# A fused transformer block on one core: another order within the queues of the first stage

## The chip, the cores and the metric

The kernel runs on one core of a Trainium2 chip. The metric is the time on the device, in microseconds (us), of one execution; less is better. The engines of a core, TensorE (PE), VectorE (DVE), ScalarE (ACT), GpSimd (POOL) and SyncE (SP, which issues the DMAs here), each work through a queue of their own in order and wait for each other by semaphores.

## What is computed

The block takes 16 batches of 256 tokens with 256 features. Per batch: a layer norm, scaled and shifted by a modulation vector; attention with 16 heads of 16; a gated residual sum; a second modulated layer norm; a mixture of eight experts with 512 hidden features each, of which a top-p rule keeps some for each token; a second gated residual sum. Cut to what matters here:

```
h = layernorm(x) * (1 + ca) + sa
x = x + ga * attention(h)
h = layernorm(x) * (1 + cb) + sb
probs = softmax(h @ router_w.T)
w = top_p_weights(probs, 0.9)      # order the experts, sum, keep up to the first beyond 0.9
for e in range(8):
    out += (silu(h @ gate_w[e].T) * (h @ up_w[e].T)) @ down_w[e].T * w[:, e:e+1]
x = x + gb * out
```

## The kernel before

Every product is made in float16 by three passes: an operand is split into a high and a low half (`_h` and `_l`, or `_eh` and `_el` for the early experts' hidden pieces), and high times high, high times low and low times high are summed in PSUM. As a rule ACT makes the high half (a copy to float16) and POOL the low half (the difference); both follow the operation that makes the full value.

Stage one does, for all batches, everything but experts 2 to 7; stage two does those, for tokens 512 at a time. The change is in stage one alone.

Stage one is a software pipeline, one iteration n for each batch, from n = -1 to 19 (`run_stage_one`). n = -1 to 5 and 14 to 19 are written out, n = 6 to 13 are a hardware loop of four passes with two iterations each. In iteration n batch n is projected to Q, K and V; batches n-1 and n-2 are in the attention; batch n-3 (`b3`) has its second layer norm transposed, is routed and runs through expert 0 (and starts expert 1); batch n-4 (`b4`) ends expert 1. An iteration has eight slots. In slot s the engines handle one pair of heads' scores (L1238, PE), their row maxima (L973, DVE), the transposed scores of another pair (L1254, PE) and their exponentials (L614, ACT), and one of the eight gated pieces of the early experts. A piece goes through five steps: gate and up products (`gate_up_piece`, L1188, PE, all of whose products have that one line), tanh (`tanh_piece`, L596, ACT), two multiplications (`gated_piece`, L947 and L952, DVE), the high half (`hidden_high`, L604, ACT), the low half (`hidden_low`, L481, POOL). The pieces share one PSUM bank, 5, so the next gate/up product waits for L952 of the piece before.

PSUM bank 6 holds in turn Q, the shares of expert 1 and expert 0, and V; bank 7 holds the second layer norm transposed, K, the router's logits in its last 16 columns, the transposed maxima, the output projection and the first layer norm transposed. Whoever fills a bank waits for the reader before. The router (L1365, called in slot 2 behind the weighted values) waits for both halves of `h2` and, since the logits lie in K's bank, for both copies of K out of PSUM (`k32_ready`, L695). The transposed maxima wait for the logits to be read (`lsh_ready`).

What else the steps of the prediction touch: on ACT the first share (L652), `h2T` and its high half (L564, L663), Q's copies and high half (L673, L678), K's copies and high half (L695, L700), the exponential of the routing (L710), the normalisations (L572), and the splits of the next expert's weights into halves (L576, L581), which some iterations carry; on DVE the statistics (L878 to L889), the routing (L892 to L938: logits, sum, probabilities, the comparisons L917, L918 and L920 of each expert with each other, join, weigh, cumulate, weights), the transposes of the attention (`turned`, `turned_back`) and the second share (L962); on POOL the division by the sum of the exponentials (`divided`, L467), the low halves of h, h2, Q, K and of the attention, the inverse deviations (L454 to L459) and the residual sum (L520 and L525, two instructions over 128x512).

The order is written out by hand in each engine's `iteration(q)`. On ACT a slot was: exponential, tanh, other work, high half of the same piece. The piece that a slot handles is this:

```
def piece_of(c, slot):
    return (c.at(-3), slot - 2) if slot >= 2 else (c.at(-4), slot + 6)
```

Of the kernel before, what the change touches and what calls it, by code (L numbers as in the profile page):

```python
# [28 lines left out]
E, I = 8, 512  # L29
# [28 lines left out]
ROUTE = 512 - TT * E  # L58
# [25 lines left out]
def adaln_block(nc, x, wqkv_t, bqkv_p, wo_t, b_o, router_t, gate_t, up_t, down_t, c_t, wmod, out):  # L84
    with ExitStack() as ctx:
# [349 lines left out]
        def _(pool):  # L435
# [40 lines left out]
            def hidden_low(c, slot):  # L476

                a, i = piece_of(c, slot)
# [5 lines left out]
            def iteration(q):  # L484
                ahead, b2, b3 = q.at(1), q.at(-2), q.at(-3)

                hidden_low(q, 0)
                divided(b2, 0)
# [9 lines left out]
                hidden_low(q, 1)  # L498

                if ahead.real:  # L500
                    inverse_deviation(mv1, ve1, rs1, nb1, 1, ahead.n)
                if q.real:
# [12 lines left out]
                hidden_low(q, 5)  # L515

                if b2.real:
# [7 lines left out]
                    pool.tensor_tensor(tile, tile, proj[:, :, :], ALU.add).then_inc(s["x1_ready"], 1)  # L525
                hidden_low(q, 6)

# [5 lines left out]
                hidden_low(q, 7)  # L533
# [23 lines left out]
        def _(act):  # L557
# [40 lines left out]
            def hidden_high(c, slot):  # L598

                a, i = piece_of(c, slot)  # L600
# [36 lines left out]
            def iteration(q):  # L637
# [3 lines left out]
                exponentials(q, 0)  # L641
                tanh_piece(q, 0)
# [11 lines left out]
                hidden_high(q, 0)  # L654
# [10 lines left out]
                exponentials(q, 1)  # L665
                if q.real:
# [11 lines left out]
                    act.activation(qh[:, :, :], q32[:, :, :], ACT.Copy).then_inc(s["qh_ready"], 1)  # L678
                tanh_piece(q, 1)
                hidden_high(q, 1)  # L680
# [8 lines left out]
                exponentials(q, 2)  # L689
                if q.real:  # L690
# [11 lines left out]
                hidden_high(q, 2)  # L702

                exponentials(q, 3)
                attention_high(b2, 0)
                tanh_piece(q, 3)
# [4 lines left out]
                hidden_high(q, 3)  # L711
# [7 lines left out]
                exponentials(q, 4)  # L719
                if ahead.real:  # L720
                    normalise(xn1, rs1, nb1, 1, xa[:, ahead.par, :, :], ahead.n)
                tanh_piece(q, 4)
                hidden_high(q, 4)
# [3 lines left out]
                exponentials(q, 5)  # L727
                tanh_piece(q, 5)
                attention_high(b2, 1)
                hidden_high(q, 5)  # L730
# [3 lines left out]
                exponentials(q, 6)  # L734
                if q.real:
# [9 lines left out]
                hidden_high(q, 6)  # L745
# [16 lines left out]
                exponentials(q, 7)  # L762
                tanh_piece(q, 7)
# [4 lines left out]
                hidden_high(q, 7)  # L768
# [30 lines left out]
        def _(dve):  # L799
# [92 lines left out]
            def route_logits(o):  # L892
                wait(dve, s["rt_done"], o.n + 1)
                logits = bank[:, 7, ROUTE:ROUTE + TT * E].rearrange("p (t e) -> p t e", t=TT)
# [103 lines left out]
            def iteration(q):  # L998
# [18 lines left out]
                gated_piece(q, 1)  # L1017
                if ahead.real:
                    wait(dve, x_in[ahead.par], 16 * (ahead.half + 1))
                    statistics(bn1, parts1, mv1, 1, xa[:, ahead.par, :, :], ahead.n)  # L1020
                if first_time(q, -1):
# [32 lines left out]
                maxima(q, 4)  # L1054
                turned(b2, 1)
                route(route_sum)
# [9 lines left out]
                route(route_probabilities)  # L1066
                gated_piece(q, 5)
                if first_time(q, 1):
                    split_gu(0, 3, 2)
# [11 lines left out]
                route(route_order)  # L1081
                gated_piece(q, 6)
                if first_time(q, 1):
# [8 lines left out]
                route(route_join)  # L1092
                gated_piece(q, 7)
                route(route_weigh, route_cumulate, route_weights)
# [430 lines left out]
```

## Time and profile before

| | |
|---|---|
| median of three runs | 1424.7 us (1423.6 to 1426.43) |
| the profiled execution | 1419.09 us |
| its span, first to last instruction | 1417.4 us |
| stage one in it | up to 655 us |
| PE busy | 1320.1 us (93%) |
| DVE busy | 963.6 us (68%) |
| ACT busy | 632.9 us (45%) |
| POOL busy | 322.4 us (23%) |
| mean granted TensorE clock | 0.975 |

A row of a timeline gives the start in us from the span's start, the duration, the engine, the line, the operation with what it writes and reads, and in brackets how long the engine had been idle before it and what ended that. "issue" is time in which the engine waited for nothing that the profile shows. A matmul's duration reaches beyond the start of the next one, since they are pipelined. The granted clock is 1.00 at 2.4 GHz and 0.50 at 1.2 GHz; values between are means over a stretch.

### The profile page before, as it was taken

The page shows a single profiled execution, that of the slowest core. Times are in us where ns is not written, and L with a number is a line of the kernel's source. Part 1 is how long each engine was busy: PE and PEld are TensorE (multiplying, and loading weights), DVE is VectorE, ACT ScalarE, POOL GpSimd, SP SyncE. Part 2 cuts the span into 40 slices and gives each one's busy share as a digit, 9 for nine tenths or more (in the row PEclk, how much of TensorE's full clock was granted, in tenths as well). Part 3 has the DMA queues.
Part 4 walks back from the last instruction along what each step waited for, and adds up shares of the span by engine and source line. Part 5 has one row for each costly group of instructions (what it writes and reads, how often), then busy time and mean ns, then how long its engine had stood idle before and what let it go on. Part 6 is the DMA issues. An engine that isn't in the chain of part 4 may idle for free.

```text
span 1417.4 us, 28431 instructions
## 1 busy us (share of the span) xinstructions
PE 1320.1 (93%) x10124; PEld 836.9 (59%) x10124; DVE 963.6 (68%) x1829; ACT 632.9 (45%) x1180; POOL 322.4 (23%) x417
## 2 busy tenths in 40 slices
PE   5779989899999899989999999999999999999997
PEld 3336666666666666666556565656665665656565
DVE  4768777777777777646666666666676666666677
ACT  3566666666555666643333333333333333333222
POOL 3235444444444444441000000000000000000332
PEclk8779999999999999999999999999999999999999
DMA  6422222222222232101000100010010002000223
GB/s 187 127 70 67 61 61 65 64 59 60 63 61 57 54 100 53 30 9 46 1 0 0 45 0 0 0 44 0 0 44 0 0 0 89 0 0 0 74 83 95
DMA packets 81529, 62.70 MB, mean 44 GB/s; under 512 B 7072, under 2 KB 75584, under 8 KB 81472
## 3 DMA queue, kind: packets, MB, share of 16 engines
q1 hardware_dynamic: 81472, 61.95, 15.6%
q8 instruction: 34, 0.56, 0.2%
q14 instruction: 23, 0.19, 0.0%
HBM read 44.99 MB, written 16.81 MB: 44 GB/s over the span
## 4 chain that ended last, share of the span: by engine, by line
PE 77%; DVE 9%; ACT 6%; issue 6%; POOL 1%; DMA 1%; ACTq 0%; DVEq 0%; SPq 0%; POOLq 0%
PE bank L1188 71%; DVE mx L973 2%; PE bank L1271 2%; PE bank L1238 2%; DVE hf_e L952 2%; DVE th_e L947 2%; ACT prob L614 2%; PE bank L1254 1%; ACT th_e L596 1%; ACT h2T L564 1%; DVE acc L962 1%; ACT q L673 1%; ACT q L695 1%; DMA qst<-nm 1%; DVE ties L917 0%
## 5 line engine op out<-in xcount | busy, mean ns | idle before, releaser
L1188 PE MATMUL bank<-h2h,gu_h 128*128 (+2 forms) x1280 | 434.4, 339 | 15.3 <-DVE hf_e L952 14.0
L1188 PE MATMUL bank<-h2l,gu_h 128*128 (+2 forms) x1280 | 433.8, 339 | 0.0
L1188 PE MATMUL bank<-h2h,gu_l 128*128 (+2 forms) x1280 | 433.6, 339 | 0.0
L1188 PE MATMUL bank<-dn_h,qst 128*128 128x256 f16 x768 | 209.3, 273 | 0.9 <-issue 0.9
L1188 PE MATMUL bank<-dn_h,kst 128*128 128x256 f16 x768 | 209.3, 273 | 0.0
L1188 PE MATMUL bank<-dn_l,qst 128*128 128x256 f16 x768 | 209.3, 273 | 0.0
L1120 DVE SCALAR_TENSOR_TENSOR prob<-prob,bank 128x512 f32<-128x512 f32 x192 | 131.6, 686 | 111.7 <-ACT prob L782 111.7
L782 ACT ACTIVATE prob<-bank 128x512 f32<-128x512 f32 x192 | 113.5, 591 | 198.5 <-PE bank L1188 198.1
L1188 PEld LDWEIGHTS bank<-h2h,gu_h 128*128 128x128 f16 x1280 | 125.9, 98 | 123.8 <-issue 34.4
L1188 PEld LDWEIGHTS bank<-h2h,gu_l 128*128 128x128 f16 x1280 | 126.3, 99 | 97.4 <-issue 0.3
L973 DVE TENSOR_REDUCE mx<-bank 128x4 f32<-128x1024 f32 x128 | 156.3, 1221 | 39.8 <-PE bank L1238 39.2
L545 POOL TENSOR_TENSOR vx<-acc,at 128x512 f32<-128x512 f32 x14 | 17.7, 1289 | 721.7 <-DVE acc L1111 721.7
L1188 PEld LDWEIGHTS bank<-h2l,gu_h 128*128 128x128 f16 x1280 | 126.1, 99 | 80.8
L614 ACT ACTIVATE prob<-bank 128x1024 f32<-128x1024 f32 x128 | 129.7, 1013 | 39.7 <-PE bank L1254 39.1
L784 ACT ACTIVATE qst<-q 128x512 f16<-128x512 f32 x96 | 60.5, 630 | 157.6 <-DVE q L1123 157.6
L481 POOL TENSOR_TENSOR hid_el<-hf_e,hid_eh 128x256 f16<-128x256 f32 x128 | 86.5, 676 | 177.3 <-ACT hid_eh L604 177.3
L784 ACT ACTIVATE qst<-hT 128x512 f16<-128x512 f32 x96 | 60.5, 630 | 148.0 <-DVE hT L1123 148.0
L1126 DVE TENSOR_TENSOR kst<-hT,qst 128x512 f16<-128x512 f32 x96 | 74.3, 774 | 66.8 <-ACT qst L784 66.8
L1126 DVE TENSOR_TENSOR kst<-q,qst 128x512 f16<-128x512 f32 x96 | 66.4, 692 | 66.8 <-ACT qst L784 66.8
L947 DVE SCALAR_TENSOR_TENSOR th_e<-th_e,bank 128x256 f32<-128x256 f32 x128 | 53.6, 419 | 84.1 <-ACT th_e L596 83.1
L604 ACT ACTIVATE hid_eh<-hf_e 128x256 f16<-128x256 f32 x128 | 53.3, 417 | 110.8 <-DVE hf_e L952 110.8
L1188 PEld LDWEIGHTS bank<-dn_h,qst 128*128 128x128 f16 x768 | 75.2, 98 | 24.9 <-issue 1.2
(143 smaller groups left out, 2090.1 us busy)
## 6 DMA issues: line engine op xcount, KB each, us to landing
qst<-q_scratch SPq DMA_DIRECT2D x96, 64.0 KB, 2.9
kst<-k_scratch SPq DMA_DIRECT2D x96, 64.0 KB, 3.1
xa<-in_x SPq DMA_DIRECT2D x16, 256.0 KB, 3.0
staged<-in_gate_t SPq DMA_DIRECT2D x8, 512.0 KB, 3.9
staged<-in_up_t SPq DMA_DIRECT2D x8, 512.0 KB, 4.8
staged<-in_down_t SPq DMA_DIRECT2D x8, 512.0 KB, 5.7
xr<-in_x SPq DMA_DIRECT2D x16, 256.0 KB, 2.8
residual<-xr SPq DMA_DIRECT2D x16, 256.0 KB, 2.2
```

The costliest lines, as they stand in the source:

```text
L481: pool.tensor_tensor(hid_el[:, i // IJ, i % IJ, :], hf_e[:, i % 2, :], hid_eh[:, i // IJ, i % IJ, :], ALU.subtract).then_inc(s["hidel_read ...
L604: act.activation(hid_eh[:, i // IJ, i % IJ, :], hf_e[:, i % 2, :], ACT.Copy).then_inc(s["hideh_ready"], 1)
L614: act.activation(prob[:, pair // 2 % 2, r:r + 2, :, :].rearrange("p a b c -> p (a b c)"), bank[:, 2:4, :].rearrange("p a b -> p (a b)"), A ...
L782: act.activation(th[j % 2], bank[:, 2 * (j % 2), :], ACT.Tanh, scale=0.5 / GU_SCALE).then_inc(s["th_ready"], 1)
L784: act.activation(hid_h[:, par, j, :], hf[j % 2], ACT.Copy).then_inc(s["hidh_ready"], 1)
L947: dve.scalar_tensor_tensor(out=th_e[:, :], in0=th_e[:, :], scalar=1.0, in1=bank[:, which, 0:S], op0=ALU.add, op1=ALU.mult).then_inc(s["sge ...
L952: dve.scalar_tensor_tensor(out=hf_e[:, i % 2, :], in0=th_e[:, :], scalar=0.5 / GU_SCALE ** 2, in1=bank[:, which, S:2 * S], op0=ALU.mult, o ...
L973: dve.tensor_reduce(mx[:, :, odd, col:col + 2].rearrange("p t i -> p i t"), bank[:, 0:2, :].rearrange("p i (t s) -> p i t s", t=TT), AX.X, ...
L1120: dve.scalar_tensor_tensor(out=sg[j % 2], in0=th[j % 2], scalar=1.0, in1=bank[:, 2 * (j % 2), :], op0=ALU.add, op1=ALU.mult).then_inc(s["s ...
L1126: dve.tensor_tensor(hid_l[:, par, j, :], hf[j % 2], hid_h[:, par, j, :], ALU.subtract).then_inc(s["hidl_ready"], 1)
L1188: mm = pe.matmul(dst, w, a, start=(i == 0), stop=(i == len(terms) - 1))
L1238: mm = pe.matmul(bank[:, i, t * S:(t + 1) * S], qe[rows, b.par, odd, k, t * P:(t + 1) * P], kh[rows, b.par, k, :], start=True, stop=True, ...
```

## The change

- A piece's high half goes one slot later on ACT, behind the next slot's exponential, and so does its low half on POOL: slot -1 stands for slot 7 of the iteration before.
- On ACT the first share of batch n-4 goes to the head of the iteration; the exponential of slot 1 goes behind Q's copies and high half; the exponential of the routing and the high halves of the attention move a little.
- On POOL the low halves of h2 and Q go ahead of the piece and the division; the low half of slot 5 goes behind the residual sum, that of slot 6 ahead of the second inverse deviation.
- The router's logits go from bank 7 to bank 6, Q's, and the router from slot 2 to the end of slot 1. Instead of K's copies it waits for Q's and for the first share. The second down projection, next in bank 6, waits for the logits' reader; the transposed maxima no longer do.
- On DVE the statistics of the first layer norm go ahead of slot 1's gated piece; the routing's probabilities and comparisons go from slots 5 and 6 to slot 4, and what follows them one or two slots ahead, so that none of it lies in slot 6 beside the residual sum but the summation.

The diff, cut to its core. First `hidden_low` on POOL (`hidden_high` on ACT alike), and `iteration(q)` on POOL:

```
 def hidden_low(c, slot):
-    a, i = piece_of(c, slot)
+    a, i = piece_of(c, slot) if slot >= 0 else piece_of(c.at(-1), 7)
...
-    hidden_low(q, 0)
-    divided(b2, 0)
+    hidden_low(q, -1)
     if b3.real:
         wait(pool, s["h2h_ready"], b3.n + 1)
...
     if q.real:
         wait(pool, s["qh_ready"], q.n + 1)
...
-    hidden_low(q, 1)
+    hidden_low(q, 0)
+    divided(b2, 0)
     inverse_deviation(mv1, ve1, rs1, nb1, 1, ahead.n)
+    hidden_low(q, 1)
     if q.real:
         wait(pool, s["kh_ready"], q.n + 1)
...
     hidden_low(q, 2)
     attention_low(b2, 0)
     hidden_low(q, 3)
     divided(b2, 1)
     hidden_low(q, 4)
     attention_low(b2, 1)
-    hidden_low(q, 5)
     if b2.real:
         wait(pool, s["proj_ready"], b2.n + 1)
...
+    hidden_low(q, 5)
     hidden_low(q, 6)
     inverse_deviation(mv2, ve2, rs2, nb2, 2, b2.n)
     if ahead.real:
         wait(pool, s["hh_ready"], ahead.n + 1)
...
-    hidden_low(q, 7)
```

`iteration(q)` on ACT:

```
-    exponentials(q, 0)
-    tanh_piece(q, 0)
     if b4.real:
         wait(act, s["w_ready"], b4.n + 1)
...
-    hidden_high(q, 0)
+    exponentials(q, 0)
+    hidden_high(q, -1)
+    tanh_piece(q, 0)
     if b3.real:
         wait(act, s["t2_done"], b3.n + 1)
...
-    exponentials(q, 1)
     if q.real:
         wait(act, s["qp_done"], q.n + 1)
...
+    exponentials(q, 1)
+    hidden_high(q, 0)
     tanh_piece(q, 1)
-    hidden_high(q, 1)
     if first_time(q, B + 3):
         first_late(2)
         first_late(3)
         act.wait_ge(s["ye_done"], TT * (EARLY * (B - 1) + 1))
         split_dn(0, EARLY)
     exponentials(q, 2)
+    hidden_high(q, 1)
     if q.real:
         wait(act, s["kp_done"], q.n + 1)
...
     tanh_piece(q, 2)
-    hidden_high(q, 2)
+    if b3.real:
+        wait(act, s["lsh_ready"], b3.n + 1)
...
     exponentials(q, 3)
-    attention_high(b2, 0)
+    hidden_high(q, 2)
     tanh_piece(q, 3)
-    if b3.real:
-        wait(act, s["lsh_ready"], b3.n + 1)
...
-    hidden_high(q, 3)
+    attention_high(b2, 0)
     exponentials(q, 4)
+    hidden_high(q, 3)
...
     exponentials(q, 5)
+    hidden_high(q, 4)
+    attention_high(b2, 1)
     tanh_piece(q, 5)
-    attention_high(b2, 1)
-    hidden_high(q, 5)
...
     exponentials(q, 7)
+    hidden_high(q, 6)
     tanh_piece(q, 7)
     normalise(xn2, rs2, nb2, 2, xr[:, b2.par, :, :], b2.n)
-    hidden_high(q, 7)
```

`iteration(q)` on DVE:

```
     maxima(q, 1)
-    gated_piece(q, 1)
     statistics(bn1, parts1, mv1, 1, xa[:, ahead.par, :, :], ahead.n)
+    gated_piece(q, 1)
...
     maxima(q, 4)
+    route(route_sum)
     turned(b2, 1)
-    route(route_sum)
+    route(route_probabilities, route_order)
     gated_piece(q, 4)
     turned_back(b2, q, 1)
     maxima(q, 5)
     second_share(b4)
-    route(route_probabilities)
     gated_piece(q, 5)
+    route(route_join, route_weigh)
     if b2.real:
         wait(dve, s["op_done"], b2.n + 1)
...
     maxima(q, 6)
-    route(route_order)
+    route(route_cumulate)
     gated_piece(q, 6)
+    route(route_weights)
     statistics(bn2, parts2, mv2, 2, xr[:, b2.par, :, :], b2.n)
     maxima(q, 7)
-    route(route_join)
     gated_piece(q, 7)
-    route(route_weigh, route_cumulate, route_weights)
```

On PE `maxima_transposed` and, where it did, `output_projection` no longer wait for `lsh_ready`. `router`, `second_down` and `iteration(q)` on PE:

```
 def router():
...
         if q.real:
-            wait(pe, s["k32_ready"], 2 * (q.n + 1))
+            wait(pe, s["q32_ready"], 2 * (q.n + 1))
+        if b4.real:
+            wait(pe, s["first_ready"], TT * (b4.n + 1))
...
-            mm = product(bank[:, 7, ROUTE + t * E:ROUTE + (t + 1) * E],
+            mm = product(bank[:, 6, t * E:(t + 1) * E],
...
 def second_down(t):
...
+        if b3.real:
+            wait(pe, s["lsh_ready"], b3.n + 1)
...
     q_or_k(1)
+    router()
     scores_transposed(q, 2)
     scores(q, 2)
     weighted_values(b2, 2)
-    router()
     gate_up_piece(q, 2)
```

## Rows read from the trace of the kernel before

**Rows 1.** List of waits of PE, 0 to 655 us: total, times, longest.

```profile
PE bank L1188 <- ACT q L695: 20.6, 13, 1.9
PE bank L1188 <- DVE hf_e L952: 14.0, 28, 0.9
```

**Rows 2.** By windows: length, busy (instructions) of PE, PEld, DVE, ACT, POOL; clock, DMA, GB/s.

```profile
302.04:339.31 37.27, 33.82 (x350) 23.26 (x346) 27.87 (x63) 23.49 (x47) 17.59 (x25) 1.00 0.24 60
502.91:538.83 35.92, 33.09 (x345) 22.83 (x343) 27.78 (x63) 23.46 (x49) 17.62 (x24) 1.00 0.35 101
339.31:455.62 116.31, 106.67 (x1034) 71.97 (x1030) 83.64 (x187) 70.49 (x141) 52.60 (x73) 0.94 0.23 58
396.00:402.00 6.00, 5.41 (x40) 3.26 (x41) 3.32 (x9) 1.73 (x5) 2.26 (x5) 0.72 0.01 3
```

**Rows 3.** Timeline of PE, one loop iteration (308.17 on) and the wait before it.

```profile
304.13 0.28 PE L1188 MATMUL bank<-h2h,gu_h 128*128 x1 [0.34 <-DVE hf_e L952]
...
308.17 0.39 PE L1254 MATMUL bank<-qst,kst 49*128 49x256 f16 x4
...
316.51 0.39 PE L1254 MATMUL bank<-qst,kst 49*128 49x256 f16 x4
...
319.83 0.18 PE L1188 MATMUL bank<-wr_h,h2h 128*128 128x8 f16 x1 [1.61 <-ACT q L695]
...
320.99 0.27 PE L1188 MATMUL bank<-h2h,gu_h 128*128 x1 [0.17 <-issue]
...
323.94 0.28 PE L1188 MATMUL bank<-h2h,gu_h 128*128 x1 [0.61 <-DVE hf_e L952]
...
333.97 0.28 PE L1188 MATMUL bank<-wq_h,hh 128*128 128x256 f16 x1 [0.69 <-DVE acc L962]
```

**Rows 4.** Timeline of PE, router of a written-out iteration.

```profile
510.32 0.17 PE L1188 MATMUL bank<-wr_h,h2h 128*128 128x8 f16 x1 [1.18 <-ACT q L695]
...
510.62 0.27 PE L1188 MATMUL bank<-h2h,gu_h 128*128 128x256 f16 x1
```

**Rows 5.** Timeline of ACT, around and in the loop iteration of rows 3.

```profile
307.30 1.09 ACT L572 ACTIVATE xn<-xr,nb,rs 128x256 f32<-128x256 f32 x2
...
313.76 1.01 ACT L614 ACTIVATE prob<-bank 128x1024 f32<-128x1024 f32 x1
314.67 0.83 ACT L673 ACTIVATE q<-bank,bias_s 128x256 f32<-128x256 f32 x2
315.67 0.63 ACT L678 ACTIVATE qh<-q 128x512 f16<-128x512 f32 x1 [0.17 <-ACT q L673]
316.20 0.37 ACT L596 ACTIVATE th_e<-bank 128x256 f32<-128x256 f32 x1
...
322.50 0.38 ACT L596 ACTIVATE th_e<-bank 128x256 f32<-128x256 f32 x1 [2.11 <-PE bank L1188]
```

**Rows 6.** Timeline of DVE: a comparison twice, statistics, second share.

```profile
301.93 1.36 DVE L920 TENSOR_TENSOR ties<-ties,earlier 128x128 f32<-128x128 f32 x1
...
318.18 0.52 DVE L882 TENSOR_TENSOR parts<-bn 128x4 f32<-128x4 f32 x1
...
333.04 0.87 DVE L962 SCALAR_TENSOR_TENSOR acc<-bank,wts,acc 128x256 f32 x2
...
596.11 0.28 DVE L920 TENSOR_TENSOR ties<-ties,earlier 128x128 f32<-128x128 f32 x1
```

**Rows 7.** Timeline of POOL: residual sum, low half of Q, division.

```profile
301.81 1.33 POOL L525 TENSOR_TENSOR xr<-xr,proj 128x512 f32<-128x512 f32 x1 [0.16 <-POOL proj L520]
...
316.38 1.16 POOL L497 TENSOR_TENSOR ql<-q,qh 128x512 f16<-128x512 f32 x1 [1.17 <-ACT qh L678]
...
329.74 0.62 POOL L467 TENSOR_TENSOR at<-tq,rec 128x256 f32<-128x256 f32 x1 [1.21 <-DVE rec L985]
```

**Rows 8.** Timeline of ACT, end of stage one (n = 19).

```profile
654.02 1.13 ACT L576 ACTIVATE gu_h<-staged 128x512 f16<-128x512 f32 x2
655.06 1.04 ACT L581 ACTIVATE dn_h<-staged 128x1024 f16<-128x1024 f32 x1
```

More of the change, by code:

```diff
@@ L476, in hidden_low @@
             def hidden_low(c, slot):
-                a, i = piece_of(c, slot)
+                a, i = piece_of(c, slot) if slot >= 0 else piece_of(c.at(-1), 7)
                 if a.real:
@@ L598, in hidden_high @@
             def hidden_high(c, slot):
-                a, i = piece_of(c, slot)
+                a, i = piece_of(c, slot) if slot >= 0 else piece_of(c.at(-1), 7)
                 if a.real:
@@ L710, in iteration @@
                     act.activation(pexp[:, :, :], lsh[:, :, :], ACT.Exp, scale=1.0 / GU_SCALE).then_inc(s["pexp_ready"], 1)
-                hidden_high(q, 3)
+                exponentials(q, 3)
+                hidden_high(q, 2)
+                tanh_piece(q, 3)
+                attention_high(b2, 0)
                 if first_time(q, 0):
@@ L893, in route_logits @@
                 wait(dve, s["rt_done"], o.n + 1)
-                logits = bank[:, 7, ROUTE:ROUTE + TT * E].rearrange("p (t e) -> p t e", t=TT)
+                logits = bank[:, 6, 0:TT * E].rearrange("p (t e) -> p t e", t=TT)
                 dve.tensor_reduce(lmax[:, :], logits, AX.X, ALU.max).then_inc(s["lmax_ready"], 1)
@@ L1080, in iteration @@
                 maxima(q, 6)
[L1081 removed]
+                route(route_cumulate)
                 gated_piece(q, 6)
+                route(route_weights)
                 if first_time(q, 1):
@@ L1323, in maxima_transposed @@
                             wait(pe, s["k32_ready"], 2 * (q.n + 1))
-                        if b3.real:
-                            wait(pe, s["lsh_ready"], b3.n + 1)
+                        elif b3.real:
+                            wait(pe, s["h2T_ready"], 2 * (b3.n + 1))
                         for t in range(TT):
@@ L1336, in output_projection @@
                             wait(pe, s["nm_ready"], b1.n + 1)
-                        if b3.real and not b1.real:
-                            wait(pe, s["lsh_ready"], b3.n + 1)
+                        elif b3.real:
+                            wait(pe, s["h2T_ready"], 2 * (b3.n + 1))
                         wait(pe, s["ah_ready"], KD * (b2.n + 1))
@@ L1369, in router @@
                         if q.real:
-                            wait(pe, s["k32_ready"], 2 * (q.n + 1))
+                            wait(pe, s["q32_ready"], 2 * (q.n + 1))
+                        if b4.real:
+                            wait(pe, s["first_ready"], TT * (b4.n + 1))
                         for t in range(TT):
                             tokens = bass.ds(S * b3.n + t * P, P)
-                            mm = product(bank[:, 7, ROUTE + t * E:ROUTE + (t + 1) * E],
+                            mm = product(bank[:, 6, t * E:(t + 1) * E],
                                          lambda k: (h2h[:, k, tokens], h2l[:, k, tokens]),
@@ L1389, in second_down @@
                             wait(pe, s["q32_ready"], 2 * (q.n + 1))
+                        if b3.real:
+                            wait(pe, s["lsh_ready"], b3.n + 1)
                         wait(pe, s["first_ready"], TT * (b4.n + 1))
@@ L1408, in iteration @@
                     gates()
+                router()
                 scores_transposed(q, 2)
@@ L1412, in iteration @@
                 weighted_values(b2, 2)
-                router()
                 gate_up_piece(q, 2)
```

45 lines of the change are left out of this document (20 added, 25 removed).

## The prediction

> **What bounds the kernel now.** I read the page's busy shares first: TensorE is busy 93% of the span, so only its idle time can be won. The list of TensorE's waits up to 655 us, where stage one ends, names it [rows 1]: 20.6 us in 13 waits for the copy of K out of PSUM (L695), 14.0 us in 28 for a gated piece (L952). Stage two, the other half of the span, is left alone by the diff. The table by windows gives 37.27 us for an iteration of the loop and 35.92 us for one written out [rows 2]. TensorE's timeline of that loop iteration shows where its idle stands [rows 3]: 1.61 us ahead of the router, 0.61 ahead of slot 3's gate/up piece, 0.69 ahead of V, 0.34 ahead of slot 7's piece, together 3.25. All 12 small router matmuls then need 1.16 us in the loop (319.83 to 320.99), but 0.30 us in the written-out iteration, whose wait is 1.18 us [rows 3, 4]. The thirteen waits are eight loop iterations and five written-out ones (n = 3, 4, 5, 14, 15).
>
> One cost more hangs on the router's wait. Three loop iterations in a row took 116.31 us, 4.5 more than three times 37.27, and right behind the router's wait the granted clock fell: 0.72 on average from 396 to 402 us, so part of it at the lower level, 1.2 GHz [rows 2].
>
> **The change part by part.** Times t run from the iteration's first matmul, 308.17 in rows 3.
>
> *Router.* It moves ahead of slot 2 and into bank 6. Its waits become Q's copies, h2's halves and the first share. In the old order K's projection ends at t = 8.34 (316.51 in rows 3); Q's half copy started at 315.67, t = 7.5, and now stands before the exponential, 0.91 earlier, so Q's copies are over by about 6.6; the low half of h2 comes from POOL at about 7.1. All are in time, so the wait goes: -1.61 in the loop, -1.18 written out. The 12 matmuls cost the same 1.16 in the loop, by the nearest row, that of the same instructions in the same loop [rows 3]; the bounds are 1.16 and 0.30 [rows 4]. That none may be hidden is my choice, since the loop's rows show them only behind a wait. The Trainium skill (TensorE: Matmul & The Clock Gate, "Wait — 56ns, not 53.3ns?") says that start-to-start never drops below about 25 ns; 0.30 us for 12 agrees, 1.16 does not, and by the page alone the sum below would be 6.9 us lower.
>
> *Exponential of slot 1 behind Q's copies.* On ACT the order was exponential 0.91, Q copies 1.00, half 0.53, start to start [rows 5]; turning it puts the exponential's end 1.53 later, from 314.77 to 316.30, t = 8.1. The scores that wait for it have their turn behind the router, t = 9.5 in the loop and 8.6 written out. So it is hidden, with 1.4 and 0.5 us to spare, and costs microsecond for microsecond beyond that.
>
> *High halves one slot later.* The ACT queue keeps the order half, tanh, and only lets the exponential pass. In slot 2 the exponential starts at 9.9, then the high half, some 0.35, K's copies 1.00 and K's half 0.53 as Q's, so tanh starts at 12.7. From tanh to the next piece's first matmul it is 1.44 (322.50 in rows 5, 323.94 in rows 3), so slot 3's piece starts at 14.2 against a turn at 13.4: idle 0.7 where it is 0.61 now. +0.1.
>
> *Routing comparisons.* They now stand in slot 4 between the reciprocal and the gated piece. One of them took 1.36 us beside POOL's residual sum (301.81 to 303.14) and 0.28 where it started just ahead of POOL's next instruction [rows 6, 7]. A vector instruction with both inputs in SBUF thus waits POOL out. In slot 6 that wait goes, and with it the 0.34 ahead of slot 7. In slot 4 they meet POOL's division, 0.62 [rows 7]: 0.62 plus three comparisons of some 0.2 and 0.3 for the join is 1.5 behind the reciprocal, where tanh is ready 0.8 earlier. The next maxima are then 0.45 later than the scores allow, and the second share, 0.87 [rows 6], with them: V's idle goes from 0.69 to 1.14. The gate/up piece of slot 5 starts some 0.3 late, inside that same wait. +0.45.
>
> *Statistics ahead of gated piece 1.* They contain an instruction that took 0.52 beside POOL [rows 6]; it now meets the low half of Q, 1.16 [rows 7]. I put the piece at 9.2 rather than 8.75, ready at 10.1, for a turn at 11.1: nothing, covered by 1.0. Without the cover it costs what the statistics are late.
>
> *POOL's queue.* The low half of slot 6's piece now stands ahead of the second deviation and of h's low half, and its high half is behind exponential 7. The second normalisation ended at 308.39, 0.2 us into the next iteration [rows 5]; with an exponential, 0.91, and some 0.4 of waiting put ahead of it that becomes 1.5. The transpose that needs it has its turn at 3.1, Q's projection at 3.6. Nothing, covered by 1.6. The SP queue keeps its order and nothing in it is passed; the DMAs move with what they wait for. The maximum row's DMA still starts behind gated piece 2 and holds slot 4 as it does now. The second down projection's new wait for the logits is met 3 us early, and the first share at the head of ACT waits for nothing late.
>
> *End of stage one.* In n = 19 the last high half now stands behind two weight halves, 1.13, and one more, 1.04 [rows 8], of which it stood ahead; some 0.9 of them fit into its old wait. TensorE is waiting for this piece: +1.25.
>
> *Sum.* Loop: -1.61 + 0.1 + 0.45 - 0.34 = -1.4, times 8 is -11.2. Written out: -1.18 + 0.55 - 0.34 = -0.97, times 5 is -4.9. The slow clock behind the router: -4.5, if no wait of that length is left. End: +1.25. Together -19.4. Against the profiled execution's 1419.1 (span 1417.4) that is 1399.7; the median of the three runs shown, 1424.7, is 5.6 above it, so 1405.3 there. I give 1405.
>
> **Rivals.**
>
> *Router hidden* (0.20). If TensorE's sequencer runs ahead while K is projected, the 12 matmuls cost 0.30 in the loop too: 8 times 0.86 is 6.9 more, 1398. For it: the sequencer's own time shows in the wait list only behind the router ("issue", 0.17 in rows 3). Against: no row has these matmuls without a wait.
>
> *Shared port takes it back* (0.14). In slot 1 POOL has three instructions in a row, Q's low half with 1.16, a piece's low half and a division with 0.62 [rows 7], and in slot 4 one. If each catches another of the two-input instructions ahead of the gated piece, both pieces are late by about 1 us more than above, and 13 iterations lose 1.0 each: 1418. Rows 6 show such waits one at a time, so I hold it for possible, not likely. The Trainium skill (SBUF — State Buffer, "Who interferes with whom") has just this rule: a DVE instruction with two SBUF inputs contends with a GpSimd one that reads SBUF, and the first to issue keeps the port to its end.
>
> *Slower: the ACT and POOL ring* (0.11). Place: from POOL's low half 6 through the deviation, the normalisation, first share, exponential 0, h2's copies and Q's copies to exponential 1, on which slot 2's scores now wait. Price: one for one once exponential 1 ends behind its turn, that is from 1.4 us on in the loop, 0.5 written out; it cancels the gain from 2.8 and 1.5 us on. At 3.0 us a loop iteration is 0.2 longer than now and a written-out one 1.5: 1.6 + 7.5 + 1.25, 1435. Against: the ring has the slack worked out above, and the waits in it were short.
>
> *No change* (0.05). The router's wait turns into one of nearly the same length for h2's low half or exponential 1: 1422 to 1427.
>
> **How the numbers follow.** The forecast as summed has 0.50; its own range, with 0 to 9 us for the clock and 0.3 us per iteration either way, is 1397 to 1413. A measurement of this kernel can tell about 0.2%, 2.8 us. Forecast, hidden router and most of the port's case are faster: 0.82. Slower is the ring and a little of no change: 0.12; the same 0.06. The range reaches from the hidden router with some clock besides, 1393, to the port's case, 1419, and leaves out the ring and no change.
>
> **What would show it.** Right: no wait of TensorE for L695 and no lower clock behind the router; the router straight behind K's projection; no wait ahead of slot 7; about 0.7 ahead of slot 3 and 1.1 ahead of V; loop iterations near 35.9 and written-out ones near 34.9; comparisons of 0.3 us, the first some 0.7; the last wait of stage one near 4.3. Wrong: a wait of slot 2's scores for L614, which is the ring; a wait ahead of slot 2's or slot 5's gate/up piece of over 0.5 us, which is the port; loop iterations under 35.2, which is the hidden router.

## The result and the profile after

The changed kernel takes 1385.8 us (median of four runs, 1384.6 to 1387.6) against 1425.5 of the kernel before (four runs, 1423.6 to 1426.4): a ratio of 0.972, 95% interval 0.971 to 0.974. The prediction had the sign right and the size wrong: 1405, range 1393 to 1419; the gain was twice the forecast. In the changed kernel's text most lines have numbers one lower (L1187 for L1188, L951 for L952). The profiled execution took 1384.8 us, span 1383.1, granted clock 0.985 (before: 1419.1, 1417.4, 0.975).

The list of waits of TensorE in stage one of the changed kernel (total, times, longest):

```profile
PE bank L1187 <- DVE hf_e L951: 18.1, 37, 1.5
PE bank L1187 <- DVE acc L961: 8.8, 12, 0.8
...
PE bank L1187 <- POOL hid_el L480: 5.5, 2, 3.9
...
PE bank L1187 <- issue: 4.8, 4, 1.8
```

The line that led [rows 1], 20.6 us for K's copy, is gone. Waits for a gated piece have grown from 14.0 to 18.1 us, and "issue", waits for which the profile shows no releaser, has come up: three of the four are the routers of n = 16 to 18, in the drain.

TensorE's timeline of a loop iteration after the change, against [rows 3]:

```profile
337.15 0.17 PE L1187 MATMUL bank<-wr_h,h2h 128*128 128x8 f16 x1
...
337.53 0.39 PE L1253 MATMUL bank<-qst,kst 49*128 49x256 f16 x4
...
339.72 0.27 PE L1187 MATMUL bank<-h2h,gu_h 128*128 x1 [0.48 <-DVE hf_e L951]
...
342.92 0.28 PE L1187 MATMUL bank<-h2h,gu_h 128*128 x1 [0.70 <-DVE hf_e L951]
...
351.05 0.28 PE L1187 MATMUL bank<-h2h,gu_h 128*128 x1 [0.20 <-DVE hf_e L951]
...
353.30 0.28 PE L1187 MATMUL bank<-wq_h,hh 128*128 128x256 f16 x1 [0.76 <-DVE acc L961]
```

The router follows K's projection with no wait, and its 12 matmuls cost 0.38 us (337.15 to 337.53) where they cost 1.16. New is 0.48 ahead of slot 2's gate/up piece; slot 3's wait is 0.70 (0.61), slot 5's 0.20, V's 0.76 (0.69); slot 7's 0.34 is gone. The terms -1.61, -0.78, +0.47, +0.11, +0.20, +0.07 and -0.34 sum to -1.88: the loop iteration of 37.27 us at full clock [rows 2] less that is 35.39, and the table by windows has 35.45 and 35.32. The first fence is the kernel before: its eight loop iterations, from the V of n = 5 to that of n = 13, and one of them. The second has the same eight of the changed kernel, and two of them.

```profile
183.99:487.55 303.56, 275.89 (x2737) 188.30 (x2737) 222.88 (x498) 187.91 (x377) 140.37 (x192) 0.98 0.23 60
...
259.04:296.70 37.66, 33.84 (x342) 23.25 (x343) 27.89 (x64) 23.48 (x48) 17.58 (x24) 1.00 0.25 64
```

```profile
176.33:459.38 283.05, 265.08 (x2736) 183.63 (x2736) 218.35 (x497) 184.15 (x376) 137.71 (x193) 1.00 0.25 64
317.85:353.30 35.45, 33.17 (x343) 22.94 (x343) 27.23 (x63) 23.00 (x47) 17.22 (x24) 1.00 0.25 63
353.30:388.62 35.32, 33.10 (x343) 22.96 (x343) 27.39 (x63) 23.03 (x47) 17.20 (x24) 1.00 0.26 63
```

Eight times 37.27 is 298.2, 5.4 us less than the 303.6. Of these 4.5 lie in the three iterations in which the clock fell (116.31 us, [rows 2]); 0.9 lie in three others at full clock, of up to 37.68 us. In every second iteration of the loop the router waited 1.9 us, not 1.61, at either clock. In the changed kernel's loop there is no stretch at the lower clock. The whole of stage one, marked by V's first matmul in each iteration (us):

| stretch | before | after | difference | forecast |
|---|---|---|---|---|
| start to V of n = 2 | 77.0 | 74.0 | -3.0 | 0 |
| to V of n = 3 | 34.7 | 33.0 | -1.8 | -1.0 |
| n = 4, 5 | 72.2 | 69.3 | -2.9 | -1.9 |
| n = 6 to 13 | 303.6 | 283.1 | -20.5 | -15.7 |
| n = 14, 15 | 71.9 | 69.1 | -2.8 | -1.9 |
| to the last wait's end | 95.6 | 93.5 | -2.1 | +1.2 |
| sum | 655.0 | 622.0 | -33.0 | -19.4 |

Stage two lost another 1.3. That is 34.3 between the two profiled executions; between the medians it is 39.8, because the profiled run of before was a fast one of its kind, 6.4 us under its median, and that of the changed kernel only 1.0. Over 45 further runs of before the time went with the granted clock: 1415.8 at 0.978, 1423 to 1424 at 0.971, 1425.4 to 1427.7 at 0.965. The changed kernel's four had 0.984 to 0.986.

### The profile page after: what moved, and what is told of

It reads as the page before. It is cut to its first block, busy times and chain, and to the rows that moved or that the text cites. A ratio compares the mean times of both kernels' runs of the same rounds, so it can differ in the third digit from the quotient of the medians.

```text
span 1383.1 us, 28458 instructions
## 1 busy us (share of the span) xinstructions
PE 1302.9 (94%) x10124; PEld 830.5 (60%) x10124; DVE 951.9 (69%) x1829; ACT 626.5 (45%) x1180; POOL 317.6 (23%) x417
## 4 chain that ended last, share of the span: by engine, by line
PE 77%; DVE 11%; issue 6%; ACT 2%; POOL 1%; DMA 1%; SPq 0%; DVEq 0%; ACTq 0%; POOLq 0%
PE bank L1187 70%; DVE mx L972 3%; PE bank L1270 2%; PE bank L1237 2%; PE bank L1253 2%; PE bank L1280 1%; DVE th_e L946 1%; DVE hf_e L951 1%; DVE tq L982 1%; DMA qst<-nm 1%; DVE bn L877 1%; DVE acc L961 1%; ACT q L695 1%; ACT th_e L595 1%; DVE parts L885 0%
## 5 line engine op out<-in xcount | busy, mean ns | idle before, releaser
L1187 PE MATMUL bank<-h2h,gu_h 128*128 (+2 forms) x1280 | 431.5, 337 | 18.2 <-DVE hf_e L951 18.1
L1187 PE MATMUL bank<-h2h,gu_l 128*128 (+2 forms) x1280 | 430.6, 336 | 0.0
L1187 PE MATMUL bank<-h2l,gu_h 128*128 (+2 forms) x1280 | 430.5, 336 | 0.0
L1187 PE MATMUL bank<-dn_h,qst 128*128 128x256 f16 x768 | 209.3, 273 | 0.9 <-issue 0.9
L1187 PE MATMUL bank<-dn_l,qst 128*128 128x256 f16 x768 | 209.3, 273 | 0.0
L1187 PE MATMUL bank<-dn_h,kst 128*128 128x256 f16 x768 | 209.3, 273 | 0.0
L1187 PEld LDWEIGHTS bank<-h2h,gu_h 128*128 128x128 f16 x1280 | 124.9, 98 | 131.5 <-issue 39.5
L1187 PEld LDWEIGHTS bank<-h2h,gu_l 128*128 128x128 f16 x1280 | 125.2, 98 | 96.3
L1187 PEld LDWEIGHTS bank<-h2l,gu_h 128*128 128x128 f16 x1280 | 125.2, 98 | 79.8
L1187 PEld LDWEIGHTS bank<-dn_h,qst 128*128 128x128 f16 x768 | 75.1, 98 | 24.9 <-issue 1.2
L1187 PEld LDWEIGHTS bank<-dn_l,qst 128*128 128x128 f16 x768 | 75.1, 98 | 23.7
```

Source lines behind the costliest of these rows:

```text
L1187: mm = pe.matmul(dst, w, a, start=(i == 0), stop=(i == len(terms) - 1))
```

## The experiments

**The parts alone.** The change has four parts: the router's place, bank and waits; the orders of ACT and POOL (high and low halves a slot later, Q's copies ahead of exponential 1); DVE's routing comparisons; the statistics ahead of gated piece 1. First the router alone, on the kernel before:

```
-            wait(pe, s["k32_ready"], 2 * (q.n + 1))
+            wait(pe, s["q32_ready"], 2 * (q.n + 1))
...
     q_or_k(1)
+    router()
```

> The kernel before with the router's part of the change alone: router between K's projection and slot 2's scores, in bank 6, with its new waits; all queue orders of ACT, POOL and DVE as before. Theory (the place of the router carries the gain): its wait goes, 1.61 us in a loop iteration and 1.2 in a written-out one; its 12 matmuls cost 0.4 instead of 1.16 in the loop; nothing new appears ahead of slot 2's gate/up piece; the clock stays at its upper level in the loop. Loop iteration 34.9 us (37.27 before, 35.4 after the whole change), median about 1389, so at least as fast as the whole change within 5 us. Rival (the queue orders carry a good part, or the new place needs them): Q's copies come behind exponential 1 and the router or slot 2's scores wait for them; loop 36 or more, median 1400 to 1415.

1395.8 us, ratio 0.980 (0.978 to 0.983): 27.7 us by itself, most of the gain. Its iterations in the loop took 35.4 and 35.9 us, eight in 285.2 us, at clock 1.00 throughout. But the transposed maxima now wait, slot 3's piece waits as before, and in every second iteration the router takes 0.59 us, between 0.38 and 1.16. From its TensorE timeline, in such an iteration:

```profile
342.36 0.17 PE L1187 MATMUL bank<-wr_h,h2h 128*128 128x8 f16 x1
...
342.95 0.29 PE L1253 MATMUL bank<-qst,kst 49*128 49x256 f16 x2
...
346.70 0.39 PE L1326 MATMUL bank<-ident,mx 128*16 128x128 f32 x2 [0.61 <-DVE mx L972]
...
348.44 0.28 PE L1187 MATMUL bank<-h2h,gu_h 128*128 x1 [0.70 <-DVE hf_e L951]
```

The wait of the transposed maxima for DVE (0.4 to 0.6) was hidden behind the router's wait before. The theory holds, but the iteration is 35.4 to 35.9 where 34.9 was expected.

The reverse, the changed kernel with the router's old place, bank and waits:

```
             if q.real:
-                wait(pe, s["q32_ready"], 2 * (q.n + 1))
+                wait(pe, s["k32_ready"], 2 * (q.n + 1))
...
     weighted_values(b2, 2)
+    router()
```

> The changed kernel with the router put back into its old place, its old bank and its old waits; the new queue orders stay. Theory (place of the router): the wait for K's copy is back, longer by the high half that now stands ahead of K's copies, 1.6 + 0.3 us, and with it the dear matmuls and the lower clock: loop iteration 37.5 to 38, median 1420 to 1432. Rival (queue orders carry it): a median under 1410.

1419.9 us, ratio 0.997 (0.995 to 0.998). Without the router's part, the rest of the change is worth 3.7 us. One wait of the old kind, on TensorE's and ACT's timelines, and two iterations by windows, with their clock:

```profile
477.31 0.18 PE L1188 MATMUL bank<-wr_h,h2h 128*128 128x8 f16 x1 [1.93 <-ACT q L696]
...
475.91 0.42 ACT L604 ACTIVATE hid_eh<-hf_e 128x256 f16<-128x256 f32 x1 [0.72 <-DVE hf_e L952]
476.23 0.82 ACT L696 ACTIVATE q<-bank,bias_s 128x256 f32<-128x256 f32 x2
...
262.23:301.75 39.52, 36.36 (x342) 24.30 (x343) 27.30 (x63) 23.09 (x47) 17.20 (x24) 0.91 0.26 62
416.57:454.26 37.69, 33.87 (x342) 23.27 (x343) 27.30 (x63) 23.09 (x47) 17.20 (x24) 1.00 0.23 59
```

With this wait the mean clock was 0.91 to 0.96 in the first five of its eight loop iterations (38.4 to 39.5 us) and 1.00 in the last three (37.6). ACT stood 0.72 us at the high half of piece 1 here, for the gated piece that now comes behind the statistics, with K's copies queued behind. So the router's wait is longer than the 1.11 us of the orders of ACT and POOL alone, below; no run separates the statistics from the comparisons in this.

The comparisons alone:

```
     maxima(q, 4)
+    route(route_sum)
     turned(b2, 1)
-    route(route_sum)
+    route(route_probabilities, route_order)
```

> The kernel before with the four moved blocks of DVE's routing comparisons alone. Theory: the 0.34 us ahead of slot 7's gate/up piece goes in 13 iterations, -4.4; V's wait grows by 0.1 to 0.4, +1 to +5; the router's wait stays at 1.6: median 1420 to 1428. Rival (the comparisons beside POOL's residual sum cost more than the wait shows): under 1418.

1423.1 us, ratio 0.999 (0.998 to 1.001): no change, as forecast for this part. The orders of ACT and POOL alone:

```
     exponentials(q, 2)
+    hidden_high(q, 1)
     if q.real:
         wait(act, s["kp_done"], q.n + 1)
...
     tanh_piece(q, 2)
-    hidden_high(q, 2)
```

> The kernel before with the queue orders of ACT and POOL alone (high halves a slot later, exponentials and first share moved, Q's copies ahead of exponential 1). Theory: the router's wait stays or grows by the high half ahead of K's copies (1.6 to 2.0), slot 2's or 3's gate/up wait grows by 0.1 to 0.5: median 1422 to 1435. Rival (late halves carry the gain): under 1412.

1410.3 us, ratio 0.990 (0.988 to 0.993): the theory was wrong, and the rival's number, under 1412, holds. These orders alone win 13.2 us, a third of the whole gain. Between the two profiled executions it is 8.3, of which 4.1 lie in the loop, at the router's wait. ACT's timeline around K's copies, before:

```profile
317.51 0.42 ACT L604 ACTIVATE hid_eh<-hf_e 128x256 f16<-128x256 f32 x1 [0.94 <-DVE hf_e L952]
317.84 1.01 ACT L614 ACTIVATE prob<-bank 128x1024 f32<-128x1024 f32 x1
318.74 0.83 ACT L695 ACTIVATE q<-bank,bias_s 128x256 f32<-128x256 f32 x2
```

And in this experiment, with TensorE's router and three windows:

```profile
314.00 1.02 ACT L614 ACTIVATE prob<-bank 128x1024 f32<-128x1024 f32 x1
314.92 0.41 ACT L604 ACTIVATE hid_eh<-hf_e 128x256 f16<-128x256 f32 x1
315.23 0.83 ACT L696 ACTIVATE q<-bank,bias_s 128x256 f32<-128x256 f32 x2
...
316.32 0.18 PE L1188 MATMUL bank<-wr_h,h2h 128*128 128x8 f16 x1 [1.11 <-ACT q L696]
...
293.69:330.47 36.78, 33.84 (x342) 23.25 (x343) 27.85 (x63) 23.15 (x47) 17.31 (x25) 1.00 0.25 61
330.47:368.56 38.09, 35.31 (x342) 23.93 (x342) 27.84 (x63) 23.11 (x47) 17.39 (x25) 0.96 0.23 59
355.50:357.00 1.50, 1.50 (x9) 1.00 (x8) 0.00 (x0) 0.00 (x0) 0.98 (x1) 0.50 0.00 0
```

In the old order ACT stood 0.94 us at its high half, for DVE, with K's copies queued behind; a slot later the half's input is there, and K's copies come 0.5 us earlier. The router's wait falls from 1.61 to 1.11. The clock still falls behind it in four of eight iterations (0.50, the 1.2 GHz level, from 354 us on, the wait having ended at 353.2). Also won here is the n = 2 of the fill, 24.7 to 22.8 us from V to V, where TensorE's wait ahead of the transposed maxima falls from 1.82 to 0.80. No batch has a piece there yet, so this comes from the other moves (Q's copies ahead of exponential 1 on ACT, or Q's low half ahead of the division on POOL); which of them, no run separates.

Both together, without comparisons and statistics:

```
-            wait(pe, s["k32_ready"], 2 * (q.n + 1))
+            wait(pe, s["q32_ready"], 2 * (q.n + 1))
...
     exponentials(q, 2)
+    hidden_high(q, 1)
```

> The kernel before with the router's part and the queue orders of ACT and POOL, without the routing comparisons' new places and with gated piece 1 still ahead of the statistics. Theory (router and queue orders add up, 27.7 and 13.2 us alone, the rest gives nothing or costs): 1383 to 1386, the same as the whole change within 3 us; no wait ahead of slot 2's gate/up piece, 0.34 ahead of slot 7's. Rival (the comparisons' places or the statistics carry part of the gain once the router no longer waits): 1390 or more.

1390.9 us, ratio 0.976 (0.974 to 0.978), where 27.7 and 13.2 would sum to 1382.6. The two overlap, since the later halves shorten a wait that the router's part removes, and the rival's number holds: 5.1 us of the whole seem to hang on the rest. Of the rest, the changed kernel with the statistics behind the piece again tells which part:

```
     maxima(q, 1)
+    gated_piece(q, 1)
     statistics(bn1, parts1, mv1, 1, xa[:, ahead.par, :, :], ahead.n)
-    gated_piece(q, 1)
```

> The changed kernel with gated piece 1 back ahead of the statistics. Theory (the statistics, held three times by POOL beside them, make gated piece 1 late and with it slot 2's gate/up piece): the 0.46 us ahead of slot 2's piece goes in eight loop iterations, nothing takes its place: 1381 to 1383. Rival (DVE is late next, at the maximum row or slot 3's piece): 1385 or more, with a new wait there.

1385.4 us, ratio 0.974 (0.972 to 0.976): no gain over the changed kernel. The wait moved by one step, to the maxima that now follow the statistics:

```profile
341.05 0.39 PE L1326 MATMUL bank<-ident,mx 128*16 128x128 f32 x2 [0.61 <-DVE mx L972]
```

So, with the router moved, the place of the statistics within slot 1 carries nothing. Only the comparisons differ between this kernel and the one before it, 5.5 us by the medians, and alone they were worth nothing. That they carry these 5.5 us is not shown. Of 6.5 us between the two profiles 0.7 lie between the V of n = 2 and that of n = 15, where the comparisons run, and 3.0 ahead of the V of n = 2, where none does. The last 2.7 lie in the drain, 96.2 to 93.5 us. 1.0 of them is there by the router of n = 18, nearly all of it a wait of 0.93 us ahead of slot 7's piece that goes with the comparisons; 1.7 come behind that router, where the clock fell in one profile and not in the other. Three of the experiments below have the changed kernel's comparisons, and there it falls again. So 1.7 us are shown for the comparisons; the rest stays open.

**Why the 12 matmuls were dear.** The router held until K's projection has ended, which is meant to keep TensorE's sequencer from running ahead, as the rival "router hidden" supposes that it does:

```
             wait(pe, s["q32_ready"], 2 * (q.n + 1))
+            wait(pe, s["kp_done"], q.n + 1)
```

> The changed kernel with one more wait ahead of the router: for the end of K's projection, the matmul right before it, so that TensorE's sequencer can't run ahead of the router while the order and all else stay. Theory (the 1.16 us of 12 matmuls in the loop of the kernel before were the sequencer's, shown because it had just been held): the router costs 0.8 to 1.0 us more in each of eight loop iterations and 0.1 to 0.3 in seven written-out ones: 1393 to 1396. Rival (what made them dear was the place or the bank): 0.2 us each, under 1390.

1393.8 us, 8.0 above the changed kernel by the medians, in the theory's range. TensorE's timeline:

```profile
342.46 0.18 PE L1187 MATMUL bank<-wr_h,h2h 128*128 128x8 f16 x1 [0.36 <-PE bank L1187]
...
343.43 0.39 PE L1253 MATMUL bank<-qst,kst 49*128 49x256 f16 x4
```

With the wait of 0.36 the 12 matmuls take 0.97 us; without it 0.38. Together that is 0.95 more, but the iteration is longer by 0.53 only (35.9), since slot 2's wait of 0.48 is gone for it. A written-out router has a wait of 0.26 and still takes 0.37. Between the V of n = 2 and that of n = 15 the profile is 5.7 us longer, 4.2 of it in the loop; the start, where no router runs, was 1.8 longer, and the drain 1.6. So the price of the matmuls is shown, and that the total met the range is in part luck.

**Place or wait.** The router back behind the weighted values, with the new bank and waits:

```
     q_or_k(1)
-    router()
...
     weighted_values(b2, 2)
+    router()
```

> The changed kernel with the router's 12 matmuls back in their old place, behind slot 2's weighted values, but in bank 6 and with the new waits, which do not ask for K's copies. Theory (the wait for K's copies was the cost, not the place): nothing the router needs is late there, its matmuls are hidden as in the changed kernel: 1383 to 1389. Rival (a place right behind the long matmuls of K's projection is what hides them): 0.8 us more in each loop iteration, 1391 to 1395.

1388.0 us, ratio 0.975 (0.973 to 0.977). Its loop iterations are those of the changed kernel, 35.32 and 35.44. Of the 4.7 us that its profile is longer, 2.5 lie ahead of the V of n = 2 (76.5 us for 74.0), where no router runs, and 0.8 in the drain, at a mean clock of 0.98. What cost was the wait for K's copies, not the place.

**What the statistics hold up.** DVE's timeline of slot 1 in the changed kernel, and POOL's beside it:

```profile
336.55 0.86 DVE L881 TENSOR_TENSOR parts<-bn 128x4 f32<-128x4 f32 x1
337.33 0.15 DVE L882 TENSOR_TENSOR parts<-bn 128x2 f32<-128x2 f32 x1
337.60 0.53 DVE L885 SCALAR_TENSOR_TENSOR parts<-parts 128x2 f32<-128x2 f32 x1
...
338.17 0.55 DVE L888 SCALAR_TENSOR_TENSOR mv<-parts 128x2 f32<-128x2 f32 x1
338.64 0.41 DVE L946 SCALAR_TENSOR_TENSOR th_e<-th_e,bank 128x256 f32<-128x256 f32 x1
...
336.23 1.16 POOL L495 TENSOR_TENSOR ql<-q,qh 128x512 f16<-128x512 f32 x1 [0.26 <-ACT qh L676]
337.45 0.67 POOL L480 TENSOR_TENSOR hid_el<-hf_e,hid_eh 128x256 f16<-128x256 f32 x1
338.07 0.62 POOL L466 TENSOR_TENSOR at<-tq,rec 128x256 f32<-128x256 f32 x1
```

Each of DVE's three instructions that take over 0.5 us ends as one of POOL's does (337.4, 338.1, 338.7); in the next experiment the same three take 0.16 to 0.17 us. The Trainium skill (SBUF — State Buffer, "Who interferes with whom") says that a vector instruction with two SBUF inputs and a GpSimd instruction that reads SBUF contend, and the first keeps the port to its end; these three agree. There the statistics go where POOL does little:

```
     maxima(q, 0)
+    statistics(bn1, parts1, mv1, 1, xa[:, ahead.par, :, :], ahead.n)
     gated_piece(q, 0)
...
     maxima(q, 1)
-    statistics(bn1, parts1, mv1, 1, xa[:, ahead.par, :, :], ahead.n)
```

> The changed kernel with the statistics moved out of slot 1, into slot 0 between its maxima and its gated piece, where DVE waits 1.9 us for a tanh and POOL works little. Theory (in slots 1 and 2 the loop is bound by DVE, whose statistics wait for POOL three times): the 0.46 us ahead of slot 2's gate/up piece goes in eight loop iterations, and no wait takes its place at the maximum row: 1381 to 1383. Rival (gated piece 0 comes late instead, or DVE is held in slot 0 as well): 1385 or more, with a wait ahead of slot 1's piece or scores.

1385.3 us, ratio 0.973 (0.970 to 0.976): the rival by its time, the theory by its loop, where each iteration takes 34.78 us and slot 2's wait is gone:

```profile
319.93:354.71 34.78, 33.10 (x343) 22.97 (x343) 25.87 (x63) 22.90 (x47) 17.35 (x24) 1.00 0.25 64
```

The loss is in the fill: n = 2 takes 24.8 us from V to V (22.8), with new waits of TensorE for DVE, 0.84 us for a maximum and 0.71 for Q's masked copies. So they move only where the early pieces run:

```
-    if ahead.real:
+    if ahead.real and b4.real:
         statistics(bn1, parts1, mv1, 1, xa[:, ahead.par, :, :], ahead.n)
```

> The changed kernel with the statistics in slot 0 from batch n = 4 on, and in slot 1 as in the changed kernel before that. Theory (in the run with the statistics always in slot 0 the loop won 0.6 us in each of nine iterations, and the fill lost 4 to 5 us, because maxima and Q's masked copies of the first batches stood behind the statistics): the fill is as in the changed kernel, the loop 34.8 us, median 1379.5 to 1381.5. Rival (the later start there has nothing to do with the order in the fill): 1384 or more, V of n = 3 again near 78 us instead of 74.

1382.0 us, ratio 0.969 (0.967 to 0.971). n = 2 is back at 22.9 and the loop at 34.77. The V that the expectation gives to n = 3 is that of n = 2, and comes at 75.7 us instead of 78.2. So it is the order in the fill. The gain on the changed kernel is 3.8 us by the medians, 4.6 by the ratios, and eight times 0.6 in the loop is 4.9.

**The end.** The last high half ahead of the weight halves in n = 19:

```
     if first_time(q, B + 3):
+        hidden_high(q, 1)
         first_late(2)
...
     exponentials(q, 2)
-    hidden_high(q, 1)
+    if not first_time(q, B + 3):
+        hidden_high(q, 1)
```

> The changed kernel with the last high half of stage one put back ahead of the three weight halves of n = 19. Theory (the prediction's term for the end was right by itself, and shorter waits in the drain before hid it): the last wait of stage one falls from 3.92 to about 2.9 us, some 1 us of the total, 1384 to 1385.5. Rival (that half waits for DVE all the same): the wait stays at 3.9.

1384.5 us, 1.3 under the changed kernel, which is within the spread of its runs; but TensorE's last wait fell as the theory said, from 3.92 to 2.99:

```profile
621.49 0.27 PE L1189 MATMUL bank<-dn_h,hid_eh 128*128 128x256 f16 x1 [2.99 <-POOL hid_el L480]
```

**V's wait.** On DVE the second share, for which V waits, goes ahead of the maxima:

```
-    maxima(q, 5)
     second_share(b4)
+    maxima(q, 5)
```

> The changed kernel with the second share ahead of the maxima of slot 5 on DVE. Theory (V, which waits for the second share to leave the bank, is late by the maxima that stand ahead): V's wait of 0.7 to 0.8 us goes in 12 iterations and nothing takes its place, since the scores of slot 6 come 2.7 us after V: 1376 to 1379. Rival (the second share then waits for the down projection, or slot 6's scores or piece are late next): 1382 or more.

1376.3 us, ratio 0.967 (0.964 to 0.970), 9.5 under the changed kernel. V waits no more, loop iterations take 34.4 and 34.5 us, nothing is late next. Two iterations by windows, and the V between them:

```profile
277.48:311.86 34.38, 32.92 (x345) 23.03 (x343) 27.38 (x63) 23.03 (x47) 17.18 (x25) 1.00 0.26 65
311.86:346.37 34.51, 32.99 (x344) 23.06 (x342) 27.23 (x63) 23.00 (x47) 17.22 (x25) 1.00 0.27 65
...
311.86 0.27 PE L1187 MATMUL bank<-wq_h,hh 128*128 128x256 f16 x1
```

**A version that beats both.** The edits together, and the comparisons behind the gated piece:

```
-    route(route_probabilities, route_order)
+    route(route_probabilities)
     gated_piece(q, 4)
+    route(route_order)
```

> The changed kernel with the three edits above together (statistics in slot 0, second share ahead of the maxima of slot 5, the last high half ahead of the weight halves) and the ordering comparisons behind gated piece 4 instead of ahead of it. If the terms add up: 3.5 us for slot 2's wait, 8.5 for V's, 1 for the end, 0.2 in each of 13 iterations ahead of slot 5's piece, 2.6: 1368 to 1372. If DVE is only late elsewhere next: 1376 or more.

1368.4 us, ratio 0.962 (0.959 to 0.964), within the range, but not term by term. A loop iteration takes 33.57 us, 1.8 less than the changed kernel's, where the waits counted in the terms come to 1.4; and n = 2 takes 25.1 us, 2.3 more, the loss that came with the statistics in slot 0, which the sum left out. The comparisons behind the piece were not run alone. With the statistics moved from n = 4 on only:

```
-    if ahead.real:
+    if ahead.real and b4.real:
```

> The version with all four edits (best), with the same restriction of the statistics to n = 4 and later. Theory: 4 us less than best's 1368.4: 1363 to 1366. Rival: 1367 or more.

1366.1 us, ratio 0.958 (0.957 to 0.960): by the ratios 4.7 us less, by the medians, taken on different chips, 2.2, which lies between the two cases. In the profiles n = 2 is back at 22.8 us, 2.3 less. One loop iteration by windows, and the one wait that is left in it:

```profile
309.60:343.17 33.57, 32.83 (x345) 22.98 (x342) 25.45 (x63) 22.87 (x48) 17.20 (x25) 1.00 0.28 67
...
333.99 0.28 PE L1193 MATMUL bank<-h2h,gu_h 128*128 x1 [0.69 <-DVE hf_e L953]
```

Last, the tanh that this wait hangs on:

```
+    tanh_piece(q, 2)
     wait(act, s["k32_ready"], 2 * (q.n + 1))
...
-    tanh_piece(q, 2)
```

> The version before it with the tanh of slot 2 ahead of K's half copy on ACT. Theory (the 0.6 to 0.7 us that are left ahead of slot 3's gate/up piece hang on this tanh, which stands behind K's half copy, 0.53 us, and DVE has 0.35 to 0.64 us free before its gated piece): 0.35 to 0.6 us less in each of some 14 iterations, 5 to 8 us less than the version without this edit. Rival (DVE or K's low half is late next): less than 2 us.

1364.3 us, ratio 0.957 (0.955 to 0.959): 1.8 less by the medians, and 0.11 in a loop iteration. The rival holds. The wait ahead of slot 3's piece is gone, and slot 3's scores now wait 0.5 to 0.6 us instead, for K's half copy where the profile shows a releaser:

```profile
334.68 0.39 PE L1244 MATMUL bank<-kh,qe 32*128 32x256 f16 x4 [0.63 <-ACT kh L704]
```

## Why the prediction was wrong

- **Router's wait** ("so the wait goes: -1.61 in the loop, -1.18 written out"): right, and shown to be the wait for K's copies, not the place.
- **Router's matmuls** ("the 12 matmuls cost the same 1.16 in the loop"): the first step that failed. They cost 0.38, 0.78 less in each of eight iterations, 6.2 us; the rival "router hidden" had this. 1.16 is what they cost behind a wait, as the added wait showed (0.97 behind 0.36). The nearest row was that of the same instructions right behind a wait, and the prediction took it as their price without one. The Trainium skill's floor (TensorE: Matmul & The Clock Gate, "Wait — 56ns, not 53.3ns?"), about 25 ns from start to start, is a lower bound: 1.16 us for 12 does not break it, and 0.38 us, 32 ns for each, lies near it.
- **Statistics** ("nothing, covered by 1.0"): failed the other way. Three of their instructions, 0.86, 0.53 and 0.55 us, ended with one of POOL's, where the prediction counted one meeting with Q's low half; slot 2's piece was 0.47 late, 3.8 us in the loop. This is the place that the rival "shared port" named, at half its price and in the loop alone.
- **Routing comparisons** (+0.45): slot 5's 0.20 and V's 0.07 came to 0.27 in the loop, and written out to 0.20 with V at its old 0.69; the run with the comparisons alone has the same two waits, 0.20 and 0.76. Mis-sized by some 0.2 in each of 13 iterations, 2.7 us.
- **High halves a slot later** (+0.1): right in the loop, 0.11. Not seen was that this order takes away a wait of ACT, so that it shortens the router's wait by 0.5 even by itself; with ACT's queue read for its own idle time (0.94 ahead of the high half) this could have been forecast. Not seen either were the 1.9 us that the other moves on ACT and POOL win in n = 2, where the forecast has nothing.
- **Exponential 1 and POOL's queue**: right; no wait of slot 2's scores in the loop, so the ring did not come.
- **End** (+1.25): right for itself, 0.93 by the run that undoes it, wrong in sum: the drain before it became 3 us shorter. By the router of n = 18, which waits 1.79 instead of 2.90 us, 1.7 of it are won, 0.9 of that ahead of slot 7's piece of n = 15; the other 1.3 come behind that router, where the clock fell before the change and not after it (mean over the drain 0.98 and 1.00). That need not be the change's doing: in the runs with the added wait, with the old place and with the second share moved it falls there again, and the drain is 0.8 to 1.7 us longer.
- **Slow clock** (-4.5): right, it is gone from the loop. The 4.5 hold some of the longer router waits (1.9 us), and 0.9 more of these in iterations at full clock were left out, since the sum took 1.61 for all eight. What failed besides is the sentence that took the profiled execution's distance from the median, 5.6, over to the changed kernel unchanged: the distance fell from 6.4 (by four runs) to 1.0, and 5.4 us of gain were left out. That it was slow clock fits the further runs, whose time goes with their clock; no trace of an unprofiled run shows it.

By size: the distance to the unprofiled runs 5.4, the loop 4.8 (matmuls 6.2, the comparisons' 1.4 there and 0.9 of longer router waits, less the statistics' 3.8), the end 3.4, the fill 3.0 (1.9 of it in n = 2, the rest no more than the start differs between kernels with the same instructions there), the written-out iterations 2.6, stage two 1.3. They make up the 20 us by which 39.8 exceeds the 19.4 of the sum; the loop, which the prediction worked out most closely, is a quarter of it.

## What to carry to other kernels

Where a wait of TensorE is followed by the lower clock, its price is more than its length, and the profiled run may be one of the cheap ones: the clock listed with each run tells how much of the median hangs on it. Before an instruction is reordered, look for idle time of its own engine just ahead of it: such a wait delays all that is queued behind, and moving it by a slot can be worth more than the slot costs. And a cost that was read behind a wait belongs to the wait until it has been seen without.

## What the runs showed of the hardware

- Twelve matmuls of 8 columns in a hardware loop took 0.38 us behind running matmuls and 0.97 behind a wait of 0.36 us; written out, they took 0.37 behind a wait of 0.26, and 0.30 behind 1.18. That the sequencer has more to do for them in the loop, and runs ahead where nothing holds it, fits these numbers; what it does there no row shows.
- An idle of 1.11 us on TensorE was followed by the 1.2 GHz level for 3 to 4 us in four of eight loop iterations and not in the other four, in the same execution at the same place. Waits of up to 0.76 us in the loop were never followed by it in these profiles.
- The start up to the V of n = 2 took between 73.6 and 76.6 us in kernels that have the same instructions there, with mean clocks of 0.80 to 0.85. So a difference of 2 us between two profiles is not yet that of an order.
